# Two heads of the second attention layer on neighbouring groups of 32 contraction rows

**Trace summary.** The page is one execution under the profiler, slowest core; times in us unless marked ns, Lnnn a source line. Parts: engine busy times, 40 slices in busy tenths (PEclk is TensorE's granted clock), DMA queues, the critical chain, the costliest instruction groups (busy, mean ns, idle before and its releaser), DMA issues.

```text
span 445.5 us, 8303 instructions
## 1 busy us (share of the span) xinstructions
PE 383.9 (86%) x2779; PEld 222.7 (50%) x2779; DVE 326.9 (73%) x677; ACT 241.0 (54%) x473; POOL 200.9 (45%) x259
## 2 busy tenths in 40 slices
PE   7867899999789968997789789997999789997980
PEld 3414454575367535654544345553345456674650
DVE  6765675656776788878898999989943695673675
ACT  3623464655925462467356957665677444553451
POOL 5034988716463593537054136645340015026541
PEclk9876999999989979998899999999999999998996
DMA  7573708109102704422024106511012002411112
GB/s 185 120 186 69 167 11 190 23 6 204 41 1 67 185 0 113 111 86 74 23 82 120 49 1 174 123 49 48 27 43 72 0 25 68 121 29 42 49 43 90
DMA packets 43406, 34.70 MB, mean 78 GB/s; under 512 B 5901, under 2 KB 39757, under 8 KB 43069
## 3 DMA queue, kind: packets, MB, share of 16 engines
q1 hardware_dynamic: 42117, 31.60, 28.0%
q0 software_dynamic: 1248, 2.57, 1.8%
HBM read 15.13 MB, written 7.89 MB: 52 GB/s over the span
## 4 chain that ended last, share of the span: by engine, by line
PE 52%; DVE 22%; POOL 6%; issue 6%; ACT 5%; SPq 4%; DMA 4%; another core or an unknown queue 1%; POOLq 0%; DVEq 0%; ACTq 0%
PE p_sc L627 7%; DVE mx L906 6%; PE p_misc L597 5%; PE p_o L659 5%; PE p_misc L528 5%; PE p_o L646 4%; SPq L1499 4%; PE p_misc L808 4%; PE p_sc L808 4%; PE p_misc L827 2%; PE p_o L819 2%; PE p_misc L701 2%; DMA region<-qx 2%; POOL kS L1366 2%; DVE xn L876 2%
## 5 line engine op out<-in xcount | busy, mean ns | idle before, releaser
L1246 ACT ACTIVATE probs<-p_sc 128x512 f32<-128x512 f32 x192 | 104.5, 596 | 73.8 <-PE p_sc L627 73.4
L906 DVE TENSOR_REDUCE mx<-p_misc 128x1 f32<-128x512 f32 x192 | 121.8, 683 | 16.2 <-PE p_misc L597 15.2
L1360 POOL TENSOR_SCALAR veps<-meanvar 128x2 f32<-128x2 f32 x16 | 3.9, 242 | 99.0 <-DVE meanvar L862 98.7
L597 PE MATMUL p_misc<-kS,qS 96*128 96x512 f16 x128 | 40.2, 386 | 5.1 <-DVE mx L906 5.0
L1402 POOL TENSOR_TENSOR psums<-probs 128x256 f32<-128x256 f32 x32 | 24.4, 763 | 39.6 <-PE p_o L653 35.8
L627 PE MATMUL p_sc<-qS,kS 128*128 128x256 f16 x256 | 40.3, 274 | 1.1 <-ACT probs L1246 0.4
L659 PE MATMUL p_o<-probs,v 128*32 128x256 f32 x512 | 40.7, 394 | 0.6 <-ACT probs L1246 0.6
L646 PE MATMUL p_o<-probs,v 128*64 128x256 f32 x256 | 35.6, 400 | 3.4 <-ACT probs L1246 3.4
L1148 DVE TENSOR_TENSOR probs<-probs,p_sc 128x512 f32<-128x512 f32 x30 | 20.6, 686 | 23.0 <-ACT probs L1324 16.4
L627 PE MATMUL p_sc<-region 128*128 128x256 f16 x256 | 35.1, 282 | 2.2 <-DVE region L920 2.2
L1324 ACT ACTIVATE probs<-p_misc 128x512 f32<-128x512 f32 x30 | 17.9, 598 | 30.6 <-PE p_sc L808 28.3
(11 more groups left out here) (221 smaller groups left out, 766.1 us busy)
## 6 DMA issues: line engine op xcount, KB each, us to landing
region<-kx SPq DMA_DIRECT2D x24, 256.0 KB, 3.9
v<-in_L_ffn_W_dram SPq DMA_DIRECT2D x24, 256.0 KB, 2.7
region<-qx SPq DMA_DIRECT2D x24, 128.0 KB, 3.9
kS<-kS SPq DMA_DIRECT2D x1, 1664.0 KB
kS<-k_scratch SPq DMA_DIRECT2D x8, 192.0 KB
k_scratch<-kx SPq DMA_DIRECT2D x4, 256.0 KB, 2.8
slots_in<-qS SPq DMA_DIRECT2D x1, 975.0 KB, 11.0
slots_in<-qS SPq DMA_DIRECT2D x1, 960.0 KB, 6.8
```

The lines of the kernel that those rows point to most:

```text
L597: pe.matmul(ps, q[:, i * P:(i + 1) * P], k, start=True, stop=True).then_inc(full, 1)
L906: dve.tensor_reduce(mx[:, b % 2, i, h:h + 1], ps, AX_X, ALU.max).then_inc(free, 1)
L1246: act.activation(probs[:, h % 8, half * 512:(half + 1) * 512], p_sc[:, half, :], ACT.Exp, scale=(DH0 if layer == 0 else DH1) ** -0.5).then ...
```

**Old kernel.**

| | before |
|---|---|
| median of 3 runs | 446.4 us (445.46 to 450.53) |
| the profiled execution, its own time | 447.3 us |
| its span in the trace | 445.5 us |
| mean granted TensorE clock | 0.949 |
| TensorE (PE) busy | 383.9 us, 86% |
| VectorE (DVE) busy | 326.9 us, 73% |
| ScalarE (ACT) busy | 241.0 us, 54% |
| GpSimd (POOL) busy | 200.9 us, 45% |
| chain of work that ended last | PE 52%, DVE 22%, POOL 6%, issue 6%, ACT 5% |
| first and last score product of the second layer | 188.6 and 339.5 us |

**Reference program.**

```python
x = x + L0_xattn(layernorm(x), ctx)     # 8 heads of 64
x = x + L0_ffn(layernorm(x))            # piecewise linear GELU, fixed point
x = x + L1_xattn(layernorm(x), ctx)     # 16 heads of 8
x = x + L1_ffn(layernorm(x))            # 8 experts, the best 2 of each token

def L1_xattn(x, y, ...):
    q = (x @ Wq + bq).reshape(B, N, 16, 8)
    k = (y @ Wk + bk).reshape(B, M, 16, 8)
    v = (y @ Wv + bv).reshape(B, M, 16, 8)
    scores = einsum('bnhd,bmhd->bhnm', q, k) * 8 ** -0.5
    attn = softmax(scores, axis=-1)
    out = einsum('bhnm,bmhd->bnhd', attn, v).reshape(B, N, 128)
    return relu(out @ W1 + b1) @ W2 + b2
```

**Change tried.** In the second layer each head's stack takes 24 rows (25 with the row of the maxima) of a group of 32, and four heads stand below each other in one tile, so `kS` and `qS` shrink to a quarter. The products of two heads that are neighbours name their row groups by `tile_position` and alternate: first head, second head, first head, second head. The score banks now belong to a head each and no more to a half of the keys. The row of the maxima is one row for a head; ScalarE copies the four rows to `mrow1` and a DMA puts them into the rows 24, 56, 88 and 120 of `qS`, where VectorE copied them before. The rows of ones and zeros and the copy of them are gone: `kS` is set to -1 once. The stacks come with four DMAs for each of the two tiles and batch, where there were two. `deep` and `none` are tiles of their own, no longer parts of `kS` and `qS`. A `pick` is one gather with no wait for the gather before, at places of its own between the experts' tiles, and the `mix` steps move. Beside this, the numbers in the tables of places (`PLACES`, `SHIFTED`, `REST`) are different almost throughout; they are left out here.

```diff
-                step("max", "max", *nxt, h, n=n)
+                if nxt[0] == 0 or h % 2 == 0:
+                    step("max", "max", *nxt, h, n=n)
...
-            put(it, h, "sc", layer, b, h)
+            if layer == 0:
+                put(it, h, "sc", layer, b, h)
+            else:
+                put(it, h, "sc", layer, b, h - h % 2, h % 2)
...
-                step("zeros", "zeros")
...
+    placed += [(SLOTS + (2.3 if n < 2 else 2 * n - 0.35), ("pick", n // 2, n % 2)) for n in range(2 * NT)]
+    placed += [(SLOTS + 4.9 + 3.8 * i, ("mix", 0, i)) for i in range(NT)]
...
-        kS = sb("kS", [P, 2, H1, C], F16)
-        qS = sb("qS", [P, 2, H1, S], F16)
+
+        kS = sb("kS", [P, 2, H1 // 4, C], F16)
+        qS = sb("qS", [P, 2, H1 // 4, S], F16)
+        deep = sb("deep", [P, 4 * FF * S])
+        none = sb("none", [P, SLOTS * WIDE])
...
-        late = kS[:, 0, :, :].rearrange("p h n -> p (h n)").bitcast(F32)
+        late = deep[:, :]
...
+        mrow1 = sb("mrow1", [4, 2, S], F16)
...
-                if layer == 1 and h % 8 == 0:
-                    pe.wait_ge(kS_landed[h // 8], 16 * (b + 1))
-                    pe.wait_ge(qS_landed[h // 8], 16 * (b + 1))
-                    if b == 1 and h == 0:
-                        pe.wait_ge(stack_copied, 16)
-                q, k = (qA[:, b % 2, h, :], kA[:, b % 2, h, :]) if layer == 0 else (
-                    qS[0:SEL1, b % 2, h, :], kS[0:SEL1, b % 2, h, :])
+                if layer == 1 and h == 0:
+                    pe.wait_ge(kS_landed, 64 * (b + 1))
+                    pe.wait_ge(qS_landed, 64 * (b + 1))
                 for i in range(T):
-                    ps, full = misc_take(pe, ("max", layer, b, h, i))
-                    pe.matmul(ps, q[:, i * P:(i + 1) * P], k, start=True, stop=True).then_inc(full, 1)
+                    if layer == 0:
+                        ps, full = misc_take(pe, ("max", layer, b, h, i))
+                        pe.matmul(ps, qA[:, b % 2, h, i * P:(i + 1) * P], kA[:, b % 2, h, :], start=True, stop=True).then_inc(full, 1)
+                        continue
+                    for j in range(2):
+                        at = 32 * ((h + j) % 4)
+                        ps, full = misc_take(pe, ("max", layer, b, h + j, i))
+                        pe.matmul(ps, qS[at:at + 3 * DH1, b % 2, h // 4, i * P:(i + 1) * P], kS[at:at + 3 * DH1, b % 2, h // 4, :],
+                                  start=True, stop=True, tile_position=(at, 0)).then_inc(full, 1)
...
-            def scores(layer, b, h):
+            def scores(layer, b, h, *half):
 
                 u = head_number(layer, b, h)
-                if h % 4 == 0:
+                if h % 4 == 0 and layer == 0:
                     pe.wait_ge(rows_set, group_number(layer, b, h // 4) + 1)
+                elif h % 4 == 0:
+                    m = group_number(layer, b, h // 4) - 2 * B
+                    pe.wait_ge(rows_placed[m % 2], 16 * (m // 2 + 1))
...
-                    pairs = [(kS[:, b % 2, h, :], qS[:, b % 2, h, :])]
+                    two_heads(b, h, *half)
+                    return
...
+            def two_heads(b, h, half):
+
+
+                u = head_number(1, b, h)
+                rows = [slice(32 * ((h + j) % 4), 32 * ((h + j) % 4) + 3 * DH1 + 1) for j in range(2)]
+                for i in range(2):
+                    kt = 2 * half + i
+                    for j in range(2):
+                        if i == 0:
+                            pe.wait_ge(sc_free[j], u + half)
+                        last = pe.matmul(p_sc[:, j, i * S:(i + 1) * S], kS[rows[j], b % 2, h // 4, kt * P:(kt + 1) * P],
+                                         qS[rows[j], b % 2, h // 4, :], start=True, stop=True, tile_position=(rows[j].start, 0))
+                        if i == 1:
+                            last.then_inc(sc_full[j], 1)
...
-                    ps, free = misc_wait(dve, ("max", layer, b, h, i))
-                    dve.tensor_reduce(mx[:, b % 2, i, h:h + 1], ps, AX_X, ALU.max).then_inc(free, 1)
+                    for head in range(h, h + 1 + layer):
+                        ps, free = misc_wait(dve, ("max", layer, b, head, i))
+                        dve.tensor_reduce(mx[:, b % 2, i, head:head + 1], ps, AX_X, ALU.max).then_inc(free, 1)
...
+                if layer == 1:
+                    return
                 heads = slice(4 * g, 4 * g + 4)
...
-                dst = qB[SEL0:SEL0 + 4, b % 2, heads, :] if layer == 0 else qS[SEL1:SEL1 + 4, b % 2, heads, :]
+                dst = qB[SEL0:SEL0 + 4, b % 2, heads, :]
...
+                    m = n - 2 * B
+                    if m >= 2:
+                        act.wait_ge(rows_placed[m % 2], 16 * (m // 2))
+                    copy_out(mrow1[:, m % 2, :], ("rows", layer, b, g), lambda ps: ps[0:4, 0:S])
...
-            def softmax(layer, b, h):
+            def softmax(layer, b, h, *part):
 
                 u = head_number(layer, b, h)
                 n = group_number(layer, b, h // 4)
                 if u == 2:
                     act.wait_ge(wc_split, 2)
+                for half in part:
+                    for j in range(2):
+                        act.wait_ge(sc_full[j], u + half + 1)
+                        if half == j == 0 and n > 1:
+                            act.wait_ge(av_done, n - 1)
+                        act.activation(probs[:, (h + j) % 8, half * 512:(half + 1) * 512], p_sc[:, j, :], ACT.Exp,
+                                       scale=DH1 ** -0.5).then_inc(sc_free[j], 1)
+                if layer == 1:
+                    return
...
-                elif n < 4:
-                    link(pool.memset(qS[:, n - 2, :, :].rearrange("p h k -> p (h k)").bitcast(F32), 0.0))
+                elif n == 2:
+                    link(pool.memset(kS[:, :, :, :].rearrange("p b g k -> p (b g k)"), -1.0))
+                elif n == 3:
+                    link(pool.memset(none[:, :], 0.0))
...
-                    link(pool.memset(kS[:, 0, :, :].rearrange("p h k -> p (h k)").bitcast(F32), 0.0))
-                    for g in range(H1 // 4):
-                        select(kS[SEL1:P, 0, 4 * g:4 * g + 4, :])
...
-            def pick(i):
-
-                for s in range(4):
-                    pool.wait_ge(y_kept[s], 16 * ((SLOTS + 3 - s) // 4))
-                if i:
-                    pool.wait_ge(picked[i - 1], 16 * 2)
-                for s in range(2):
-                    pool.indirect_dma_start(picks[0][:, s, i, :], None, d_out,
-                                            bass.IndirectOffsetOnAxis(ap=slot_id[:, 0, s, i:i + 1], axis=0)).then_inc(picked[i], 16)
+            def pick(i, s):
+
+                if i == s == 0:
+                    for n in range(4):
+                        pool.wait_ge(y_kept[n], 16 * ((SLOTS + 3 - n) // 4))
+                pool.indirect_dma_start(picks[0][:, s, i, :], None, d_out,
+                                        bass.IndirectOffsetOnAxis(ap=slot_id[:, 0, s, i:i + 1], axis=0)).then_inc(picked[i], 16)
...
-                    heads = slice(8 * i, 8 * i + 8)
-                    for scr, dst, landed in ((dk, kS, kS_landed), (dq, qS, qS_landed)):
-                        if dst is qS and i == 0:
-                            sp.wait_ge(q_bounced, 32 * (b + 1))
-                            if b == 1:
-                                sp.wait_ge(zeroed, 32)
-                        view = scr[b].rearrange("s (d h) n -> (s d) h n", h=H1)
-                        sp.dma_start(dst[0:3 * DH1, b % 2, heads, :], view[:, heads, :]).then_inc(landed[i], 16)
-
-            def zeros():
-
-                misc_done(sp, ("z0", 1))
-                sp.wait_ge(stack_init, 5)
-                sp.dma_start(kS[3 * DH1:P, 1, :, :], kS[3 * DH1:P, 0, :, :]).then_inc(stack_copied, 16)
+                for scr, dst, landed in ((dk, kS, kS_landed), (dq, qS, qS_landed)):
+                    if dst is qS:
+                        sp.wait_ge(q_bounced, 32 * (b + 1))
+                    view = scr[b].rearrange("s (d g j) n -> j (s d) g n", g=H1 // 4, j=4)
+                    for j in range(4):
+                        sp.dma_start(dst[32 * j:32 * j + 3 * DH1, b % 2, :, :], view[j]).then_inc(landed, 16)
+
+            def rows(layer, b, g):
+
+
+                if layer == 0:
+                    return
+                m = group_number(layer, b, g) - 2 * B
+                misc_done(sp, ("rows", layer, b, g))
+                sp.dma_start(qS[3 * DH1:P:32, b % 2, g, :], mrow1[:, m % 2, :]).then_inc(rows_placed[m % 2], 16)
```

More of the change, by code:

```diff
@@ L40 @@
 PLACES = {
-    0: {"max": (-4.62, 1.13), "sum": 1.39, "av": (2.76, 1.36), "f_ln": 7.78, "f_xn": -8.15, "f_xT": -1.23,
-        "up0": (-2.85, 0.45), "round": 7.95, "floor": 6.62, "nodes": -8.25, "slope": 5.04, "interp": 7.44,
[3 rows of a table removed]
[L46 to L49, removed]
[3 rows of a table removed]
[L53 to L56, removed]
```

(86 more changed lines are left out.)

53 lines of the change are left out of this document (4 added, 49 removed), and 28 rows, old and new, of tables (PLACES, SHIFTED).

**After the run.** Slower: a run takes 3.3% more time than it did.

The change made the kernel slower: 462.6 us (median of 10 runs, 459.1 to 465.9) against 448.5 us for the kernel before in the same session; the ratio is 1.033, 95% interval 1.028 to 1.039. The profiled execution took 459.0 us, 457.2 us of it the span.

A forecast was written before the change was run, and what follows sets the result against it. The prediction took TensorE and VectorE to bound the second layer's attention together, with VectorE becoming the limit. It summed 446.4 - 17 (copies and idle time) - 1 (gathers) + 1 (added waits) to about 429 us, range 418 to 443 us.

The forecast's parts named there:

- Two engines bound the attention, TensorE and VectorE: Second layer's attention, 188.6 to 339.5 us: in three 20 us windows TensorE is busy 16.3 to 19.4, VectorE 17.5 to 18.7.
- the nine tenths: VectorE's busy share in the second layer's attention, so the freed matmul time could not come back whole.
- Pairs on neighbouring row groups overlap: Second layer's maxima and score products: if pairs overlap, each of the two groups falls towards half.
- This takes 35 to 40 us off TensorE: Maxima's products (40.2 us) and scores' (40.3 us) each fall towards half, about 35 to 40 us off TensorE's work.
- So VectorE becomes the limit: In the attention VectorE loses only the maxima's copies and becomes the limit; 17 us saved in all.
- some 9 us were to be saved: VectorE's idle time in the attention that went with late products and copies, counted at some 9 us.
- VectorE loses the copies of the maxima, 8 us: Copies of the maxima in the attention, 7.6 us on VectorE, counted as 8 us saved.
- the DMA in their place costs little: Between the maxima and the scores, a DMA of a few microseconds stands against the saving.
- Added waits at the score banks: Pairs need both score banks: 64 steps at about 0.27 us, 17 us, mostly inside TensorE's slack; 1 us in the sum.
- The single gathers give about 1 us: The gathers issued singly were put at 1 us saved.
- The way to the slower side: Pairs do not overlap on row groups; 17 us of bank waits on TensorE's path, less 8 us of copies: 455 us.

**Why the prediction was wrong.**

The prediction was 429 us, faster; the kernel took 462.6 us against 448.5, slower by 3.3% (2.8 to 3.9). The main cause of the measured outcome is that products which contract only 24 or 25 rows brought TensorE's granted clock down: the mean clock in the second layer's attention fell from 0.98 to 0.78, whole stretches ran at 0.50, and all products slowed, the unchanged ones too. The number that shows it: with the order, the pairs, the banks and the DMA of the new kernel, and the groups widened to 63 and 64 rows, the kernel took 444.2 us, 18 us less, and its attention 149.9 instead of 166.4 us (the kernel before took 448.5 and 447.9 us beside the two). The new order and the banks by head are a second, smaller cost.

Point by point:

- Two engines bound the attention, TensorE and VectorE: right. Before, they were busy for 134.9 and 127.1 of 151.2 us; for VectorE that is 84%, less than the nine tenths that the forecast read from three windows.
- Pairs on neighbouring row groups overlap: right. Four score products took 0.39 instead of 0.61 us, two maxima's products 0.39 instead of 0.60 us. The Trainium skill, TensorEngine Tiling (Array Packing), Key Properties, says that different tiles can execute matmuls in parallel; the trace agrees. The ground given for it was weaker than it looked: that 512 weighted sums of 394 ns occupy only 40.7 instead of 202 us. Score products that follow each other on the whole array do the like (256 of 274 ns, 70 us, occupy 40.3), because each starts about 0.11 us after the last and not at its end. Eight weighted sums pass in 0.57 us, 0.07 us each, so what runs side by side there is a factor of about 1.6, not 5.
- This takes 35 to 40 us off TensorE: mis-sized. At the full clock 0.22 us for each of 64 score groups of four and 0.21 us for each of 64 pairs of maxima are 27.5 us. The forecast halved a group's whole busy time, but the last product's own duration in it, 0.27 to 0.38 us, does not shrink; the places where more than two products ran at a time come on top. In the kernel as it is the two groups fell by 16.4 us, from 80.5 to 64.1.
- "So VectorE becomes the limit": this is the step that failed. It carried the matmul durations of a clock of 1.00 over to products of a quarter of the rows, and the sum had no term for the clock. TensorE's busy time in the attention rose from 134.9 to 144.8 us, and VectorE, relieved to 116.5 us, waited for it: its idle time in the attention, of which some 9 us were to be saved, rose from 24.1 to 49.9 us. Even with groups of 64 rows VectorE was not the limit (busy 116.1 of 149.9 us, idle 33.8), and the kernel gained 4 us where 17 were forecast.
- What took its place is the clock, and the rows brought it down, not the idle time that overlap opens. In the old kernel with only the rows cut (24 and 36, one product at a time) TensorE had no idle time at all from 224 to 280 us, its mean clock there was 0.54, and the kernel took 487 and 492 us in two runs and 503 in two more, against 448. That run also changes more often between products of different size on the array (up to 32, up to 64 or more rows or output columns; 222 times in the attention against 134), which took about 0.1 us where it was measured and might lower the clock too; but the kernels with 25 and with 64 rows change equally often, 165 and 167 times, at clocks of 0.78 and 0.90 in the attention. Issuing the 24- and 25-row pairs twice made TensorE busier and left the kernel's clock at 0.89, with 477.2 us. One result goes the other way: a product of 96 rows ahead of each few-row pair did not lift the clock (0.86 to 0.87, 505.2 us), and it raised the changes to 437; why is open. The Trainium skill, TensorE: Matmul & The Clock Gate, What's actually happening, says that the clock follows how busy the engine has been recently. Here an engine without idle time was held at 0.50, so busy time as the profile counts it is not the whole of it, and the measurement decides.
- VectorE loses the copies of the maxima, 8 us, and the DMA in their place costs little: right. VectorE's work in the attention fell by 10.6 us, and TensorE waited 0.7 us for that DMA in all.
- Added waits at the score banks lie mostly inside TensorE's slack: undersized at 1 us net. With full rows, and so without overlap, the new order and the banks by head took 162.1 us for the attention, 10.9 us more than the old kernel. The overlap and the way of the maxima without VectorE, taken together, repay that: with groups of 64 rows the attention takes 12.2 us less than this, at 149.9 us, and VectorE's work in it is 8.9 us less.
- The single gathers give about 1 us: the part behind the attention became 2.4 us shorter. What of it the gathers gave and what the new places was not tested; the first gather waits as long for the stores as before, 21.0 against 21.1 us.
- The way to the slower side was named as pairs that do not overlap, with 455 us. They do overlap; the slower side came from the clock, which the forecast did not name.

The attention's four terms close: 151.2 us before, + 10.9 for order and banks, - 12.2 for the overlap at 64 rows and VectorE's copies together, + 16.5 for going from 64 to 25 rows, = 166.4 us. They close by construction, each being the difference of two of the kernels. The last is the largest and the only one that turns a small gain into a loss. The terms come from single profiled executions, and the kernels with full rows and with 64 rows ran at clocks of 0.93 and 0.90 in the attention, so some clock is in the second and third too. Why the wide groups still lose the clock at times, and whether overlap at 0.98 would give the rest of the forecast, stays open; it wasn't tried.
